# Reads summed over a head's rows by 32-column 0/1 matrices, four values in a row in four quarters of the array; one out product; orders chosen anew

### What is the reference?

```python
vq = x @ vq_w.T
v, q = jnp.split(vq, 2, axis=-1)
k = jax.nn.sigmoid(x @ key_w.T + key_b)
# k, v reshaped to (n, t, H=16, D=8)
upd = (1.0 - k)[..., :, None] * v[..., None, :]
decay = k[..., :, None]
_, kv = jax.lax.associative_scan(combine, (decay, upd), axis=1)   # kv: n t h d e
qh = q.reshape(n, t, H, D)
h = jnp.einsum('nthd,nthde->nthe', qh, kv).reshape(n, t, HID)
return h @ out_w.T + out_b
```

### Which lines change?

`attend` takes the read as the moving operand (512 columns) and a stationary 0/1 matrix of 32 columns that sums the 8 rows of each head. Its 32 output partitions are one quarter of `y1_bank`; two values share a quarter, each with its 16 rows (the other 16 columns of its matrix are zero), and consecutive values take the quarters 0, 1, 2, 3, 0, 1, 2, 3. The direct term is added by VectorE (`sum_heads`), and one product with the out weights (`attend_out`) turns the sum into `y1_bank`. The attend pack shrinks, there are six read buffers instead of four, the order of the values on the partitions follows `SLOTS`, and the lists of steps of the four engines are in a new order, in which `attend` mostly stands in fours.

```diff
-READS = 4
+READS = 6
+SLOTS = (0, 2, 4, 6, 1, 3, 5, 7)
+PICKED = 2 * HEADS
...
-    ("attend", (("out_b", P), ("out_w_rep", HD * P), ("out_w", P))),
+    ("attend", (("out_b", P), ("pick", 2 * PICKED), ("out_w", P))),
...
+            def sum_heads(a):
+                dve.wait_ge(attended, HD * (a + 1))
+                dve.wait_ge(direct_ready, a + 1)
+                nc.vector.tensor_tensor(direct[a % 2][:], y1_bank[:], direct[a % 2][:], ALU.add).then_inc(heads_summed, 1)
...
             def replicate(a, e):
-                if e % (HD // 2) == 0:
-                    pe.wait_ge(dv_ready, 2 * a + 1 + e // (HD // 2))
+                if e in (0, 2):
+                    pe.wait_ge(dv_ready, 2 * a + 1 + e // 2)
...
-                nc.tensor.matmul(rep_bank[e % 2][:], rep_r[:, e, :], dvalue_parts[a % 2][e // (HD // 2)][:], start=True,
+                nc.tensor.matmul(rep_bank[e % 2][:], rep_r[:, e, :], dvalue_parts[a % 2][SLOTS[e] // (HD // 2)][:], start=True,
                                  stop=True).then_inc(rep_ready, 1)
...
             def attend(a, e):
                 pe.wait_ge(*read_done(a, e))
...
-                for j in range(NT):
-                    ins = nc.tensor.matmul(y1_bank[:, tile(j)], read[:, e % READS, tile(j)], out_w_rep_sb[:, e, :],
-                                           start=(e == 0 and j == 0), stop=False, skip_group_check=True)
-                ins.then_inc(attended, 1)
-
-            def attend_direct(a):
-                pe.wait_ge(direct_ready, a + 1)
-                for j in range(NT):
-                    ins = nc.tensor.matmul(y1_bank[:, tile(j)], direct[a % 2][:, tile(j)], out_w_sb[:],
-                                           start=False, stop=(j == NT - 1), skip_group_check=True)
-                ins.then_inc(y1_ready, 1)
+                slot = SLOTS[e]
+                nc.tensor.matmul(y1_bank[slot // 2 * PICKED:(slot // 2 + 1) * PICKED, :], pick_sb[:, slot % 2, :],
+                                 read[:, (HD * a + e) % READS, :], start=(slot % 2 == 0), stop=(slot % 2 == 1),
+                                 skip_group_check=True).then_inc(attended, 1)
+
+            def attend_out(a):
+                pe.wait_ge(heads_summed, a + 1)
+                per_tile(y1_bank, direct[a % 2], lambda j: out_w_sb).then_inc(y1_ready, 1)
...
+                attend(1, 0)
+                attend(1, 1)
+                attend(1, 2)
+                attend(1, 3)
...
+    pick = np.zeros((P, 2, 2, HEADS), np.float32)
+    for n in range(2):
+        pick[:, n, n, :] = np.kron(np.eye(HEADS, dtype=np.float32), np.ones((HD, 1), np.float32))
```

More of the change, by code:

```diff
@@ L339, in read_state @@
                     pool.wait_ge(attended, HD * a + e + 1 - READS)
-                nc.gpsimd.tensor_tensor(read[:, e % READS, :], state[:, e % STATES, :], query[:, a * T:(a + 1) * T],
+                nc.gpsimd.tensor_tensor(read[:, (HD * a + e) % READS, :], state[:, e % STATES, :], query[:, a * T:(a + 1) * T],
                                         ALU.mult).then_inc(read_ready_pool, 1)
@@ L727, in _ @@
             high_gelu(1, 2, 3)
+            move_x1(3)
             whole_gelu(1, 2, 3)
@@ L891, in read_state @@
                     dve.wait_ge(attended, HD * a + e + 1 - READS)
-                nc.vector.tensor_tensor(read[:, e % READS, :], state[:, e % STATES, :], query[:, a * T:(a + 1) * T],
+                nc.vector.tensor_tensor(read[:, (HD * a + e) % READS, :], state[:, e % STATES, :], query[:, a * T:(a + 1) * T],
                                         ALU.mult).then_inc(read_ready, 1)
@@ L1049, in _ @@
             scan(0, 1)
-            scan(0, 2)
+            low_values(0, 1)
+            route_on(0)
             read_state(0, 0)
             read_state(0, 1)
-            read_state(0, 2)
-            low_values(0, 1)
+            scan(0, 2)
+            route_on(1)
             scan(0, 3)
-            route_on(0)
             scan(0, 4)
             scan(0, 5)
-            route_on(1)
+            read_state(0, 2)
             read_state(0, 4)
+            scan(0, 6)
             route_on(2)
-            scan(0, 6)
+            value_steps(1)
+            scan(0, 7)
             read_state(0, 5)
-            scan(0, 7)
+            read_state(0, 7)
+            direct_product(0)
+            low_values(1, 0)
             route_on(3)
-            value_steps(1)
+            sum_heads(0)
+            low_values(1, 1)
             route_on(4)
-            read_state(0, 7)
+            value_steps(2)
+            norm_sum(0, 0)
             route_on(5)
[L1070 to L1075, removed]
             norm_stats(0, 0)
             norm_moments(0, 0)
+            route_on(6)
             norm_varied(0, 0)
+            route_on(7)
             scan(1, 0)
             norm_shift(0, 0)
-            direct_product(1)
+            scan(1, 1)
             read_state(1, 0)
-            value_steps(2)
-            scan(1, 1)
             scan(1, 2)
+            scan(1, 3)
             norm_sum(1, 0)
@@ L1090, in _ @@
             norm_varied(1, 0)
-            scan(1, 3)
+            scan(1, 4)
+            low_values(2, 0)
             norm_shift(1, 0)
-            scan(1, 4)
             scan(1, 5)
             read_state(1, 4)
+            direct_product(1)
             scan(1, 6)
-            low_values(2, 0)
             scan(1, 7)
+            low_values(2, 1)
+            scan(2, 0)
+            direct_product(2)
             mask_gram(0)
-            scan(2, 0)
-            top_remainder()
[L1102 to L1106, removed]
+            value_steps(3)
+            read_state(1, 6)
+            scan(2, 1)
+            residual_of_metric(0)
+            read_state(2, 0)
+            sum_heads(1)
+            norm_sum(2, 0)
+            top_remainder()
             norm_stats(2, 0)
-            rounding_flag()
             norm_moments(2, 0)
             norm_varied(2, 0)
-            scan(2, 1)
+            norm_sum(0, 1)
+            norm_stats(0, 1)
             norm_shift(2, 0)
-            read_state(2, 0)
+            norm_moments(0, 1)
             read_state(2, 1)
-            norm_sum(0, 1)
+            norm_varied(0, 1)
+            rounding_flag()
             scan(2, 2)
+            norm_shift(0, 1)
+            scan(2, 3)
             low_x3(0)
[L1118 to L1123, removed]
-            read_state(2, 3)
[L1125 to L1129, removed]
+            scan(2, 4)
+            scan(2, 5)
+            read_state(2, 3)
             norm_sum(1, 1)
-            low_product(0, 2)
-            low_product(0, 3)
             norm_stats(1, 1)
@@ L1135, in _ @@
             norm_varied(1, 1)
-            direct_product(3)
+            product(0, 0)
             norm_shift(1, 1)
-            read_state(2, 4)
-            scan(2, 5)
             low_values(3, 0)
+            product(0, 1)
+            product(0, 2)
             scan(2, 6)
             scan(2, 7)
-            scan(3, 0)
+            product(0, 3)
+            direct_product(3)
+            low_product(0, 2)
+            low_product(0, 3)
+            mask_gram(1)
+            low_values(3, 1)
+            read_state(2, 4)
             read_state(2, 6)
             read_state(2, 7)
-            mask_gram(1)
+            scan(3, 0)
             scan(3, 1)
-            low_values(3, 1)
+            residual_of_metric(1)
             read_state(3, 0)
-            low_gelu(0, 1, 3)
             read_state(3, 1)
-            scan(3, 2)
-            residual_of_metric(1)
-            scan(3, 3)
+            sum_heads(2)
             norm_sum(2, 1)
             norm_stats(2, 1)
+            scan(3, 2)
+            low_gelu(0, 1, 3)
             norm_moments(2, 1)
@@ L1168, in _ @@
             low_x3(1)
-            norm_out(0, 2)
-            read_state(3, 2)
+            read_state(3, 3)
+            scan(3, 5)
             norm_sum(3, 0)
[L1172 to L1175, removed]
             norm_sum(1, 2)
@@ L1179, in _ @@
             norm_varied(1, 2)
+            product(1, 0)
+            product(1, 1)
+            norm_out(1, 2)
             product(1, 2)
             product(1, 3)
-            norm_out(1, 2)
             low_product(1, 2)
             low_product(1, 3)
+            mask_gram(2)
             scan(3, 6)
+            read_state(3, 4)
             read_state(3, 5)
             read_state(3, 6)
-            norm_stats(3, 0)
-            mask_gram(2)
             scan(3, 7)
             read_state(3, 7)
+            norm_stats(3, 0)
             residual_of_metric(2)
+            sum_heads(3)
+            low_gelu(1, 1, 3)
             norm_sum(2, 2)
@@ L1568, in without_weights @@
                 replicate(0, 1)
-                sum_query(0)
-                replicate(0, 2)
+                first_project_query()
                 project(3)
                 project(4)
+                replicate(0, 2)
                 replicate(0, 3)
-                attend(0, 0)
-                attend(0, 1)
```

(112 more changed lines are left out.)

210 lines of the change are left out of this document (100 added, 110 removed).

### Where does the old version spend its time?

One profiled execution on the slowest core, in us unless ns is written; L12 is line 12 of the kernel. 1 busy time (PEld: TensorE's weight loads), 2 busy tenths in 40 slices (PEclk: granted clock), 3 DMA queues, 4 the chain that ended last, 5 costly groups with the idle time before them and its releaser, 6 DMA issues.

```text
span 189.2 us, 2901 instructions
## 1 busy us (share of the span) xinstructions
PE 174.3 (92%) x957; PEld 138.6 (73%) x957; DVE 139.0 (73%) x367; ACT 124.5 (66%) x207; POOL 74.5 (39%) x69
## 2 busy tenths in 40 slices
PE   7899998987999999999999999899899999899940
PEld 7557763864988889897799898687688875476930
DVE  0699998999999989989999658538722583624671
ACT  3894787769149878327776651578976578876820
POOL 1022303762253438226043076442539332289520
PEclk9999999999999999999999999999999999999997
DMA  4869520100001000000000000000001000000202
GB/s 115 257 164 417 246 75 10 50 8 3 0 3 53 5 0 0 0 3 0 0 0 2 3 2 0 0 3 0 0 2 55 3 0 0 2 0 22 68 25 59
DMA packets 6705, 7.83 MB, mean 41 GB/s; under 512 B 545, under 2 KB 5665, under 8 KB 6433
## 3 DMA queue, kind: packets, MB, share of 16 engines
q1 hardware_dynamic: 6688, 7.63, 12.3%
HBM read 6.58 MB, written 1.05 MB: 40 GB/s over the span
## 4 chain that ended last, share of the span: by engine, by line
PE 69%; DVE 13%; issue 9%; ACT 4%; POOL 2%; POOLq 0%; DVEq 0%; ACTq 0%
PE c_bank L1430 35%; PE y_bank L1335 10%; PE b_bank L1364 6%; DVE state L882 4%; PE b_bank L1359 2%; PE rep_bank L1322 2%; PE sum_bank L1430 2%; PE b_bank L1430 2%; PE b_bank L1391 2%; PE c_bank L1266 2%; DVE read L892 1%; PE b_bank L1406 1%; PE b_bank L1399 1%; PE y_bank L1342 1%; POOL read L340 1%
## 5 line engine op out<-in xcount | busy, mean ns | idle before, releaser
L882 DVE TENSOR_TENSOR_SCAN state<-rep_bank,keep 128x256 f32<-128x256 f32 x62 | 38.5, 672 | 0.3 <-PE rep_bank L1322 0.2
L1335 PEld LDWEIGHTS y_bank<-attend_pack,read 128*128 128x128 f32 x256 | 31.6, 191 | 4.1 <-issue 1.6
L1335 PE MATMUL y_bank<-attend_pack,read 128*128 128x128 f32 x256 | 32.8, 277 | 0.4
L347 POOL TENSOR_TENSOR rstd<-varied,power 128x4 f32<-128x4 f32 x15 | 15.2, 1012 | 22.9 <-DVE varied L941 21.5
L356 POOL TENSOR_TENSOR hid_odd_low<-hid,hid_odd_high 128x512 fp32r<-128x512 f32 x12 | 15.5, 1301 | 17.7 <-ACT hid L595 17.7
L595 ACT ACTIVATE hid<-c_bank,scales_pack 128x512 f32<-128x512 f32 x31 | 21.1, 684 | 0.0
L1430 PE MATMUL c_bank<-hid_even_high,hidden_rounded 128*128 128x512 f32 x64 | 19.6, 417 | 0.5 <-ACT gate L578 0.5
L589 ACT ACTIVATE hid_odd_high<-c_bank,scales_pack 128x512 fp32r<-128x512 f32 x16 | 11.0, 690 | 13.7 <-PE c_bank L1430 13.7
L589 ACT ACTIVATE hid_even_high<-c_bank,scales_pack 128x512 fp32r<-128x512 f32 x15 | 10.3, 688 | 13.7 <-PE c_bank L1430 13.5
L1430 PE MATMUL c_bank<-hid_odd_low,hidden_rounded 128*128 128x512 f32 (+1 forms) x64 | 18.4, 393 | 0.8 <-DVE hid_odd_low L1037 0.5
L1430 PE MATMUL c_bank<-hid_even_low,hidden_rounded 128*128 128x512 f32 x64 | 18.4, 397 | 0.0
(11 more groups left out here) (195 smaller groups left out, 364.1 us busy)
## 6 DMA issues: line engine op xcount, KB each, us to landing
hidden_pack<-hidden SPq DMA_DIRECT2D x2, 1024.0 KB, 10.3
xt<-x_tok SPq DMA_DIRECT2D x4, 256.0 KB, 2.9
xT_lent<-x_chan SPq DMA_DIRECT2D x3, 256.0 KB, 5.0
mlp_pack<-mlp SPq DMA_DIRECT2D x1, 768.0 KB, 7.3
out<-xT_lent SPq DMA_DIRECT2D x3, 256.0 KB, 2.3
attend_pack<-attend SPq DMA_DIRECT2D x1, 640.0 KB, 4.8
metric_pack<-metric SPq DMA_DIRECT2D x1, 448.0 KB, 5.9
xT_lent<-x_chan SPq DMA_DIRECT2D x2, 128.0 KB, 2.6
```

What stands on the lines that cost most here:

```text
L347: nc.gpsimd.tensor_tensor(rstd[n][:], varied[n][:], power[:], ALU.pow).then_inc(ln_rstd[n], 1)
L882: ins = nc.vector.tensor_tensor_scan(state[:, e % STATES, at], rep_bank[e % 2][:, at], keep[:, a * T + s * SEQ:a * T + (s + 1) * SEQ], 0.0 ...
L1335: ins = nc.tensor.matmul(y1_bank[:, tile(j)], read[:, e % READS, tile(j)], out_w_rep_sb[:, e, :], start=(e == 0 and j == 0), stop=False, s ...
```

### How long did it take before?

| | |
|---|---|
| time, median of 3 runs | 190.48 us (190.29 to 190.7) |
| profiled execution: its own time, its span | 191.1 us, 189.2 us |
| granted TensorE clock, mean | 0.993 of full speed |
| PE busy | 174.3 us (92%), 957 matmuls |
| VectorE (DVE) busy | 139.0 us (73%) |
| ScalarE (ACT) busy | 124.5 us (66%) |
| GpSimd (POOL) busy | 74.5 us (39%) |
| chain that ended last | PE 69%, DVE 13%, issue 9%, ACT 4%, POOL 2% |

### What did the forecast say?

PE and VectorE, nearly full from 10 to 110 us, were taken as the bound. PE's 12.9 us saved, partly given back by VectorE, became about 10 us at the end: 180.5 us predicted, range 174.5 to 189.0 us.

### What happened to the run time?

New time over old: 1.014, so slower.

| | before | after |
|---|---|---|
| time, median | 190.38 us (189.72 to 190.7, 4 runs) | 192.39 us (192.32 to 195.04, 4 runs) |
| ratio, 95% interval | | 1.014 (1.0104 to 1.0176) |
| profiled execution, span | 191.1 us, 189.2 us | 192.36 us, 190.6 us |
| PE busy, matmuls | 174.3 us, 957 | 164.5 us, 765 |
| VectorE busy | 139.0 us | 144.0 us |

What follows compares the result with a forecast made beforehand.

Steps and rivals of the forecast that it cites:

- Gain comes only if products in different quarters of the array overlap.: Attention reads on PE: one after another nothing would be gained, 8 x 0.86 us against 8 x 0.89 us.
- The second record of one value overlaps only the first of the next, nine slots of 0.43 us for eight values: Attention reads on PE: eight two-record values fill nine slots, 3.9 us instead of 7.1 us.
- PE saves 12.9 us, about 10 us of it reach the end, and the new order brings or costs about one.: Whole kernel: four groups save PE 12.9 us, about 10 us at the end; smaller attend pack and order, one either way.
- VectorE's 93.5 us of work: VectorE's work, which the prediction placed in the first 110 us, before adding four additions, for about 96 us.
- this stage can end near 100 us: Stage up to 110 us: with about 96 us of VectorE work it can hardly end before 100 us.
- VectorE's four additions give back 2.8 us.: VectorE, between each group's last read and out product: four additions of 0.69 us each, 2.8 us, give back part.
- The way to the other side: Attention reads: quarters do not overlap, PE saves nothing, about 0.5 us lost per group, 192 us; chance of slower 0.13.

### Why was the prediction wrong?

**The main cause.** The change is two things at once, products that overlap and new orders of the steps to go with them, and they nearly cancel. The new orders with the old products took 204.57 us, 14 us more than before; putting in the new products brought 12 us of that back, to 192.39 us. In the trace the saved PE time stands as idle time. A four of reads costs 1.19 us instead of 3.56 us, about 19 us over the kernel at the full clock. But between 10 us and the first MLP product of the first group of tokens, PE had 3.4 us without work before (46.06 - 42.68) and 12.4 us after (50.64 - 38.22), and that product came 4.6 us later, at 60.64 instead of 56.06 us. Only from there is PE nearly full. There 14 of the 32 values were still to be worked before and 15 after, which is about 8 us less PE time (14 x 0.89 = 12.5 us against 3.75 fours x 1.19 = 4.5 us); PE's busy time behind the product fell by 5.0 us, its idle time grew by 1.8 us, and the span got 3.2 us. So +4.6 - 3.2 = +1.4 us in the spans (189.2 and 190.6 us), and 190.38 against 192.39 us in the medians.

**"Gain comes only if products in different quarters of the array overlap."** Right, and shown: with all values in one quarter four of them took 3.55 us instead of 0.99 us and the kernel 206.45 us. "The second record of one value overlaps only the first of the next, nine slots of 0.43 us for eight values" was wrong: eight values take 1.98 us, not 3.9 us.

**"PE saves 12.9 us, about 10 us of it reach the end, and the new order brings or costs about one."** This is the step that failed, in two ways. First, its own numbers did not allow 10 us. It took VectorE's 93.5 us of work as lying in the first 110 us and concluded that this stage can end near 100 us. They lie between 10 and 110 us; the first 10 us hold another 3.5 us. With the four additions that is 96.3 us of work from 10 us on, so VectorE alone allows no end before 106 us, and a gain of at most 3.7 us. (PE's use in that stretch is 8.3 to 10 us of each 10, not 7 to 10.) Second, it let the steps close up until an engine is full and put the order at one microsecond. They stand in fixed lists and wait for one another. The order was worth 14 us with the old products, and the new products in the old order (as far as they fit) took 201.62 us, 11 us more than before, with the clock at half for about 24 us. Orders and products are made for each other, so their effects cannot be added up one by one.

**What VectorE's load has to do with it.** The new order puts 4.4 us more of VectorE's work ahead of the first MLP product (48.70 against 44.26 us), in a stretch where VectorE is 96% in use both times; that matches the 4.6 us by which the product is later. With half of the scans left out, 12.7 and 13.2 us of VectorE's busy time, the changed kernel took 189.49 us and the kernel before 189.6 us. So VectorE's load is bound up with the 2 us that the change lost, but not with the 10 us that it was to gain: with 7.4 us of room on VectorE up to the first MLP product, that product still came 3.7 us later than in the kernel before with the same left out (58.34 against 54.68 us), and the saved PE time did not show. Which of the waits between the engines holds the rest stays open. Two attempts to bring the first MLP product ahead by moving a few steps ended at 196.05 us, as another step then came too late, and at 193.82 us, where the clock stood at half for 5.6 us more behind that product.

**"VectorE's four additions give back 2.8 us."** They took 2.7 us of VectorE's time. Whether they cost any of the kernel's time is not shown: without them it took 192.82 us, but with the clock at half for about 17 instead of 10 us.

**Left out of the prediction: the clock.** The emptier PE fell to 1.2 GHz (a granted clock of 0.50 of 2.4 GHz) twice, for about 10 us in all: around 40 to 43 us after PE had waited 2.3 us for ScalarE, and around 57 to 63 us after waits of 1.9 us and less. Before, the clock was at 1.00 up to 180 us. With useless products in the gaps it stayed at 1.00 there, and the kernel took 191.6 us, a ratio of 1.005 instead of 1.014. That is 0.8 us of the median, part of the loss, and it leaves the kernel still slower than before.

**The way to the other side.** The prediction named 192 us for it, by quarters that do not overlap. That the time came close is luck, as the reason was wrong: the quarters overlap, and without overlap it is 206 us.

### What carries over to other kernels?

PE time saved counts only where PE is what the next stage waits for; find the step from which the busy engine is full to the end, and count the saving behind that step and the shift of that step separately. An engine with 96% in use is not thereby the only limit: take work off it and see. Count the busy time of a stretch from where the stretch starts, and not from zero. In kernels with fixed lists of steps, an order belongs to its durations, and what the engine saves can be less than what the new order loses. When two runs are compared, compare their clocks too: in three experiments here the half clock stood for 3 to 7 us longer than in the changed kernel, and what the step under test was worth could not be told.

### What did the runs show of the hardware?

- Four fp32 products of 512 columns, each with a stationary matrix of 128 rows and 32 columns in its own quarter of the array, and with its own quarter of the partitions of one PSUM bank, take 0.99 us for eight records, 3.6 times as fast as in one quarter (3.55 us, 0.44 us a record). The Trainium skill, page "TensorE: Matmul & The Clock Gate", section "Measured speedup vs the span model", has 2.38 times for three column tiles and a span of one product plus about 4 ns per further tile; the trace agrees that column tiles overlap, but three further products of two records each added more than that (two records one after another are 0.88 us, and the four took 0.11 us more).
- The group behind a four takes 0.20 us more than elsewhere (1.09 against 0.89 us). The Trainium skill, page "TensorEngine Tiling (Array Packing)", section "Key Properties", says that a change of tiling mode drains TensorE; the rows agree with that, and no run here separates a drain from other causes.
- The granted clock can fall to half within a kernel that has PE in use for 86% of its span, and come back: it stood at 0.50 for about 3.4 and then 6.9 us, in stretches where before it was 1.00. Keeping it at 1.00 there was worth 0.8 us of the median.
